# Second attention: the product with the inverses and the next statistics change places on VectorE

## What was changed

`att1` of tile t-2 is issued before `norm_stats` of tile t-3, and no longer after it. Both stay in the same place between the maximum and the subtraction, and in the last step between the halves. Nothing is added or removed; no wait's text changes.

```diff
             def between(i, k, norms=None):
+                att1(i, k)
                 if 2 * i + k > 0:
                     norm_stats(tile_of(i, k - 1))
-                att1(i, k)
                 if norms is not None:
                     mean_shifts(norms)
```

## The computation

```python
def _L1_xattn_ref(src, tgt, attention_mask, Wq, Wk, Wv, Wo):
    q = (tgt @ Wq.T).reshape(b, t, H, HD).transpose(0, 2, 1, 3)
    k = (src @ Wk.T).reshape(b, s, H, HD).transpose(0, 2, 1, 3)
    v = (src @ Wv.T).reshape(b, s, H, HD).transpose(0, 2, 1, 3)
    scores = jnp.einsum('bhtd,bhsd->bhts', q, k) / np.sqrt(HD)
    scores = jnp.where(mask, scores, -jnp.inf)
    attn = jax.nn.softmax(scores, axis=-1)
    out = jnp.einsum('bhts,bhsd->bhtd', attn, v)
    return out.transpose(0, 2, 1, 3).reshape(b, t, d) @ Wo.T
...
x = x + jnp.tanh(g_xattn[1]) * _L1_xattn_ref(ctx_1024, _layernorm(x, axis=-1), ...)
x = x + jnp.tanh(g_ffn[1]) * _L1_ffn_ref(_layernorm(x, axis=-1), ...)
```

## Baseline

| | before |
|---|---|
| median of 3 runs | 675.38 us |
| profiled execution, its own time | 679.14 us |
| its span | 677.2 us |
| TensorE matmul busy | 654.9 us (97%) |
| VectorE busy | 387.3 us (57%) |
| ScalarE busy | 308.3 us (46%) |
| GpSimd busy | 193.3 us (29%) |
| chain that ended last, TensorE's share | 90% |

### Profiler output for the unedited kernel

How to read it: one execution, slowest core, us unless ns; L and a number is a source line. 1 busy time by engine, 2 the same in 40 slices (tenths; PEclk the granted TensorE clock), 3 DMA queues, 4 the chain that set the end, 5 groups by cost and what they waited for, 6 DMA issues and landing times.

```text
span 677.2 us, 12383 instructions
## 1 busy us (share of the span) xinstructions
PE 654.9 (97%) x4078; PEld 445.2 (66%) x4079; DVE 387.3 (57%) x949; ACT 308.3 (46%) x596; POOL 193.3 (29%) x216
## 2 busy tenths in 40 slices
PE   8999999999999999899999899999999999999993
PEld 8677677677674443488887546657556777777682
DVE  4788877878833643888978558222434444444431
ACT  3454345345355545587887441110433444444520
POOL 3100000000000000598677103661023234333324
PEclk9999999999999999999999799999999999999997
DMA  9772000000007000000392001332644567676643
GB/s 294 208 226 56 0 1 0 0 0 0 0 17 233 0 0 9 2 2 3 108 380 75 31 1 40 130 114 95 194 110 107 122 173 180 178 180 179 155 107 39
DMA packets 54109, 63.50 MB, mean 94 GB/s; under 512 B 11394, under 2 KB 38100, under 8 KB 54066
## 3 DMA queue, kind: packets, MB, share of 16 engines
q1 hardware_dynamic: 46146, 52.68, 24.1%
q0 software_dynamic: 7920, 10.27, 9.1%
HBM read 46.12 MB, written 16.65 MB: 93 GB/s over the span
## 4 chain that ended last, share of the span: by engine, by line
PE 90%; POOL 3%; DVE 3%; issue 2%; ACT 1%; DMA 1%; POOLq 0%; SPq 0%; ACTq 0%; DVEq 0%
PE ps L636 80%; PE ps L639 9%; POOL masks L571 1%; POOL masks L568 1%; DMA early<-in_wk 1%; DVE stats L1915 0%; POOL out_rows L594 0%; ACT work L1421 0%; POOL masks L569 0%; ACT work L1498 0%; DVE x_rows L2202 0%; POOLq L155 0%; POOL rstd L528 0%; DVE maxes L2050 0%; DVE work L2056 0%
## 5 line engine op out<-in xcount | busy, mean ns | idle before, releaser
L636 PE MATMUL ps<-middle,work 128*128 128x256 f32 (+5 forms) x856 | 173.4, 411 | 1.2 <-ACT work L1421 0.8
L636 PEld LDWEIGHTS ps<-middle,work 128*128 128x128 f32 (+1 forms) x856 | 113.0, 163 | 49.2 <-issue 30.2
L1421 ACT ACTIVATE work<-ps 128x512 f32<-128x512 f32 (+1 forms) x202 | 81.5, 442 | 135.8 <-PE ps L639 125.0
L594 POOL DMA_INDIRECT out_rows<-masks x43 | 68.6, 1595 | 144.3 <-DMA out_rows<-masks 57.9
L636 PE MATMUL ps<-work,late 128*32 128x128 f32 (+2 forms) x928 | 100.3, 314 | 0.0
L636 PEld LDWEIGHTS ps<-work,late 128*32 128x32 f32 (+1 forms) x928 | 82.9, 148 | 20.3 <-issue 12.5
L636 PE MATMUL ps<-early,late 128*128 128x512 f32 (+2 forms) x192 | 77.8, 608 | 0.3 <-ACT early L1571 0.3
L636 PE MATMUL ps<-late,work 32*128 32x154 f32 (+2 forms) x528 | 76.2, 397 | 1.6 <-DVE work L2245 1.6
L639 PE MATMUL ps<-consts_sb,work 128*128 128x128 f32 (+1 forms) x520 | 76.1, 275 | 1.7 <-DVE work L1925 1.5
L639 PEld LDWEIGHTS ps<-consts_sb,work 128*128 128x128 f32 (+1 forms) x520 | 60.7, 140 | 17.9 <-issue 11.3
L528 POOL TENSOR_TENSOR rstd<-var_eps,minus_half 128x4 f32<-128x4 f32 (+1 forms) x11 | 14.3, 1304 | 196.0 <-DVE var_eps L1937 195.9
(11 more groups left out here) (256 smaller groups left out, 901.0 us busy)
## 6 DMA issues: line engine op xcount, KB each, us to landing
late<-in_w SPq DMA_DIRECT2D x36, 512.0 KB, 4.4
early<-in_w SPq DMA_DIRECT2D x16, 512.0 KB, 10.5
expert_rows<-work SPq DMA_DIRECT2D x34, 130.0 KB, 3.1
work<-expert_rows SPq DMA_DIRECT2D x34, 130.0 KB, 3.1
middle<-in_w SPq DMA_DIRECT2D x8, 512.0 KB, 8.2
out_rows<-x_rows SPq DMA_DIRECT2D x4, 512.0 KB, 3.0
x_rows<-in_x SPq DMA_DIRECT2D x2, 768.0 KB, 11.1
late<-in_ws SPq DMA_DIRECT2D x3, 512.0 KB, 3.9
```

The source lines that it names most:

```text
L594: pool.indirect_dma_start(out[:, :], bass.IndirectOffsetOnAxis(ap=index, axis=0), rows, None, compute_op=ALU.add).then_inc(q["e_add"], 16)
L636: return nc.tensor.matmul(o, l, r, start=start, stop=stop, **kw)
L1421: return nc.scalar.activation(o, i, ACT.Copy)
```

## A guess before measuring

The prediction took TensorE to bound the second attention: no gain in normal steps, a delay that barely fits, and a last-step gain turned into a longer wait sum to about 0 us, giving 675.3 us, range 673.8 to 677.0 us.

## Measured

Change in run time: +0.38%.

The changed kernel took 677.94 us (median of 22 runs), the kernel before 675.38 us (median of 22); the ratio is 1.0038 with a 95% interval of 1.0026 to 1.0049, so the change made the kernel slower by 1.8 to 3.3 us. The forecast was 675.3 us, between 673.8 and 677.0 us.

What follows compares the result with a forecast made beforehand.

Steps and rivals of the forecast that it cites:

- The product starts 0.33 us sooner: Normal step, second attention: the product takes the statistics' start, 358.02 and not 358.35, releasing the projection 0.33 us sooner.
- The subtraction moves by about 0.18 us: Normal step: the subtraction now waits for the statistics to land, moving from 358.68 to about 358.86.
- the exponentials would have room for it: Normal step: the subtraction ends at 360.29, the exponentials begin at 360.34, so the delay still fits, barely.
- the sum: Whole kernel: gains and delays of the new order together come to about 0 us.
- The strongest case against it: 0.18 us delay reaches TensorE through exponentials in 13 or so steps: 677.7 us, or 679 with a clock fall; no own chance.
- TensorE's wait for the product: Last step: TensorE waits 0.70 us for the product; the projection was to come 0.33 us sooner.
- the wait for the widened inverses behind it: Last step: TensorE idles 1.77 us for ScalarE's widened inverses; the 0.33 us gain was to lengthen this wait.
- TensorE gains nothing from an earlier product in an ordinary step: Normal step: the projection has no wait to lose (product ended 358.76, projection began 358.85), so 0.33 us sooner buys nothing.

## Afterwards

### Why the prediction was wrong

**The outcome and its main cause.** The kernel became slower, 677.94 against 675.38 us, and was forecast unchanged at 675.3 us. The main cause is an instruction of 0.17 us that the change does not touch: VectorE's addition of epsilon to 128x4 variances, which stands twice inside the pipeline of the second attention. The change brought VectorE to it about 0.45 us later, after GpSimd's first sum of the exponentials (1.3 us) had begun, and there the addition took 0.99 and 0.97 us, ending with GpSimd's instruction. The stretch from the first to the last exponential grew from 81.69 to 83.55 us, 0.28% of the kernel's time, which lies within the measured slowdown of 0.26 to 0.49%. The new order put into the kernel before in just the two steps ahead of those additions gave 83.19 us; the old order put back in just those two steps gave 82.19; and the new order everywhere with epsilon added on GpSimd gave 82.32. So 1.4 to 1.5 of the 1.86 us hang on the order in two steps, and 1.2 us on that one instruction. The rest, and a part of those two steps, is a wait: with VectorE's wait for the statistics taken away and the additions still shut out the stretch was 82.60 us, 0.95 us less. The shares overlap and do not add up.

**"The product starts 0.33 us sooner" was the first step that failed.** It started 1.69 us after the maximum's start before and 1.72 us in the changed kernel. Its operand, the widened inverses that ScalarE copies out, was not ready; the statistics had filled that wait. Already in the kernel before, ScalarE's copy ended 0.13 us after the time at which the forecast let the product start. The prediction took the product to be held by the instruction ahead of it, because the kernel before showed no idle time there. Such a wait shows as no idle time while other work covers it. The change laid 0.28 us of the wait bare and moved the statistics' whole time behind the product.

**"The subtraction moves by about 0.18 us" was mis-sized.** It moved by 0.55 us against the maximum's start (2.02 to 2.57 us). The forecast had counted only the wait for the statistics to land. The measured 0.55 us are the later start of the first of the two instructions between maximum and subtraction (0.36 us: 1.72 us after the maximum's start where the statistics had started at 1.36), the wait for the statistics to land (0.17 us: the subtraction follows them by 0.51 us, where instructions without a wait follow each other by 0.34) and rounding. That the exponentials would have room for it was therefore wrong too: they waited 0.20 us for the subtraction. The last four whole steps took 21.41 us in all and not 20.92; with the wait for the statistics taken away they took 20.89. The early steps lost nothing, which fits the room that the kernel before had: there the exponentials started about 0.5 us after the subtraction's end in most steps up to tile 8, and 0.23 to 0.24 us after it from tile 11 to 13.

**What the sum did not hold** was the main cause, a term put at nothing without a reason. The prediction looked at TensorE, ScalarE and one ordinary step of VectorE, and said nothing of GpSimd beyond the tail. The strongest case against it named a delay of 0.18 us in each of 13 steps, 677.7 us in all. That time is close to the measured one by luck, as the way to it was not: four late steps lost 0.12 us each, most others nothing, and two lost 0.65 and 0.97 us (the last two half steps gave 0.20 us back). Where the margin was, the kernel before showed: the addition started 0.11 and 0.08 us ahead of GpSimd's sum.

**What held, and what was not tested.** In the last step TensorE's wait for the product fell from 0.70 to 0.30 us (forecast: by 0.33), and most of the gain went into the wait for the widened inverses behind it, as forecast (1.77 us before, 2.06 us after). That TensorE gains nothing from an earlier product in an ordinary step was not put to the test, as the product came no earlier there.

**What stays open.** In both traces of the changed kernel the granted clock fell to half (0.50, 1.2 GHz) at 282 us, after TensorE had been idle for 1.47 us, and the way from there to the first exponential took 1.6 us longer (9.08 and 9.07 us); in both traces of the kernel before, after 1.46 and 1.47 us of idle time, it stayed at full (7.48 and 7.49 us). The instructions up to there are the same in both. Behind the stretch the clock went the other way, and that part took 11.96 and 11.99 us against 13.78 and 13.74. The two nearly cancel in these traces. None of the four edited kernels had the fall at 282 us, and the one with the new order in two steps had none behind the stretch either (11.16 us for that part). The part behind the last statistics, in which no instruction changed its place, took 292.3 and 291.1 us before, 290.4 and 289.3 us in the changed kernel and 289.4 to 291.9 us in the edited ones, so it alone varies by more than the whole effect. Whether the clock's falls follow from the change or from the execution was not settled. They are not needed for the slowdown: among executions with a mean granted clock of 0.996 or more the changed kernel was slower by 1.5 and 1.75 us, near the stretch's 1.86 us. The part of the measured 2.56 us beyond that is less than the times can tell.

### What to carry to other kernels

Before two independent instructions change places, ask of each what it may be covering: an instruction without idle time before it can still have an operand that arrives just in time. Moving it forward then gains nothing and pushes the other one back. Look then at all that comes behind on that engine until it next waits, and at what the neighbouring engine starts meanwhile. A tiny instruction of VectorE that GpSimd can shut out, as this addition, is either ahead of GpSimd's long one or waits for its end. Here a margin of 0.1 us decided over 0.8 us, twice, so such margins belong to the count.

### What the runs showed of the hardware

- VectorE's TENSOR_SCALAR of 128x4 takes 0.17 us alone. Started 0.34 us after a GpSimd TENSOR_TENSOR of 1.31 us it took 0.99 us, started 0.15 us after it 1.18 us; in all eight instances, in four traces, it ended 0.02 to 0.03 us after GpSimd's instruction. The wait stands in the instruction's own duration and not as idle time before it, so the views of waits do not list it: it shows only as one long instance of a short operation.
- The Trainium skill (SBUF — State Buffer, "Who interferes with whom") says that VectorE and GpSimd share a pair of ports, that whoever comes first holds it for the whole instruction, and that a tensor_scalar is among the operations that can ask for it, when it runs in a mode that uses two ports. The traces agree, with 0.99 and 1.18 us against 0.17; in which mode the addition ran no trace shows.
- The same section says that a reduction of VectorE does not contend with GpSimd on this chip. The traces agree: with epsilon added on GpSimd a maximum that started 0.33 us into GpSimd's sum took 1.44 us, as it does elsewhere.
- Not every short instruction is shut out: in the changed kernel VectorE's four aggregations (128x6 to 128x2) started with GpSimd's sum, within 0.01 us, and took 0.32 us in all, the same as ahead of it in the kernel before.
- When GpSimd's sum comes second nothing is lost that shows: with the addition 0.11 us ahead of it the sum took 1.31 us.
